# Two of four probability tiles per step turned by VectorE blocks and DMAs through DRAM instead of by TensorE

## The diff under test

The tiles of head groups 0 and 1 are turned by TensorE as before; ScalarE copies tile 0 and VectorE tile 1, into a `PT` with another layout. Tiles 2 and 3 are turned in blocks of 32 by 32 by VectorE into `TD` (`spin`), which one DMA of 128 x 4 pieces of 1 KB writes to DRAM (`hop`) and four DMAs of 128 pieces of 1 KB each read back into `PT`, so that the blocks land on the right partitions. The reciprocals of two tiles are taken in one instruction, the gather of the relative values is done in two halves, and TensorE's products, the next sequence's projections, and VectorE's list are put in another order. The 48 query copies and their GpSimd products come one step later, and are issued between these DMAs.

```diff
+FARC = 2
+MOVES = NROW
...
+HOP = 2 * NCHUNK * QUAD
...
-        PT = sb("PT", [P, SLOTS, NCHUNK, NROW, 2 * P])
+        PT = sb("PT", [P, SLOTS, 2, NROW, NROW, NCHUNK, QUAD])
+        TD = sb("TD", [P, 2, NROW, 2, NCHUNK, QUAD])
...
-        ORM = sb("ORM", [P, NH, BLOCK])
+        ORM = sb("ORM", [P, NH, HALF])
...
+        hop = nc.dram_tensor("hop", [2 * NROW * P, HOP], F32, kind="Internal").ap()
...
+            def write(t):
+
+                sp.wait_ge(S["spun"], 2 * (t + 1))
+                if t > 1:
+                    sp.wait_ge(S["moved_odd" if t % 2 else "moved_even"], 16 * MOVES * (t // 2))
+                sp.dma_start(bass.AP(tensor=hop.tensor, offset=t % 2 * NROW * P * HOP, ap=[[HOP, P], [P * HOP, NROW], [1, HOP]]),
+                             TD[:, t % 2, :, :, :, :].rearrange("p a r c q -> p a (r c q)")).then_inc(S["written"], 16)
+
+            def read(t):
+
+                p = t // 2
+                sp.wait_ge(S["written"], 16 * (t + 1))
+                if p >= SLOTS:
+                    sp.wait_ge(S["ov"], ROUNDS * ((p - SLOTS) // 2 + 1))
+                for g in range(NROW):
+                    sp.dma_start(PT[:, p % SLOTS, t % 2, g, 2:NROW, :, :],
+                                 bass.AP(tensor=hop.tensor, offset=(t % 2 * NROW * P + QUAD * g) * HOP, ap=[[P * HOP, NROW], [HOP, QUAD], [1, HOP]]))\
+                        .then_inc(S["moved_odd" if t % 2 else "moved_even"], 16)
+
+            for t in range(STEPS):
+                b, m = t // NSTEP + 1, t % NSTEP - FIRST_MASK + 1
+                write(t)
+                if b < NB and m == -1:
+                    query_out(b)
+                if b < NB and 0 <= m < MASKS:
+                    query_copies(b, m)
+                read(t)
...
-                    pool.wait_ge(S["inv"], NROW * n + r + 1)
+                    pool.wait_ge(S["inv"], 2 * n + r // 2 + 1)
...
-                            pe.wait_ge(S["pt_act"], 2 * (n - 1)) if n > 1 else None
+                            pe.wait_ge(S["pt_act"], n - 1) if n > 1 else None
                         elif r == 1:
-                            pe.wait_ge(S["pt_dve"], 2 * (n - 1)) if n > 1 else None
+                            pe.wait_ge(S["pt_dve"], n - 1) if n > 1 else None
...
                 pe.wait_ge(S["norm"], NROW * t + r + 1)
-                if r < 2:
-                    pe.wait_ge(S["prob"], NROW * t + r + 3)
-                else:
-                    pe.wait_ge(S["pt_act" if r == 2 else "pt_dve"], 2 * t + 1)
+                pe.wait_ge(S["prob"], NROW * t + r + 3)
...
-                pe.wait_ge(S["pt_act"], 2 * (t + 1))
-                pe.wait_ge(S["pt_dve"], 2 * (t + 1))
+                pe.wait_ge(S["pt_act"], t + 1)
+                pe.wait_ge(S["pt_dve"], t + 1)
+                pe.wait_ge(S["moved_odd" if t % 2 else "moved_even"], 16 * MOVES * (h + 1))
...
+            def gather(k, half):
+
+                pe.wait_ge(S["orm"], P // QUAD * (2 * k + half + 1))
                 for j in range(P // QUAD):
-                    m = pe.matmul(ps[QUAD * j:QUAD * j + HD, 6, 0:ROUNDS * BLOCK], GATHER[:, :],
-                                  seen(ORM[:, j, :], [[HPR * BLOCK, ROUNDS], [1, BLOCK]]), start=False, stop=True, skip_group_check=True)
+                    m = pe.matmul(ps[QUAD * j:QUAD * j + HD, 6, :].rearrange("p (r q) -> p r q", r=ROUNDS)[:, :, HALF * half:HALF * (half + 1)],
+                                  GATHER[:, :], seen(ORM[:, j, :], [[HPR * HALF, ROUNDS], [1, HALF]]), start=False, stop=(half == 1),
+                                  skip_group_check=True)
                 m.then_inc(S["acc"], 1)
...
                 if phase == 1 and k >= 0:
+                    values(k, 0)
+                    gather(k, 0)
+                    values(k, 1)
+                elif phase == 2 and k >= 0:
                     relative_values(4 * k + 2)
                     relative_values(4 * k + 3)
-                elif phase == 2 and k >= 0:
-                    values(k, 1)
-                elif phase == 3 and k >= 0:
-                    values(k, 3)
+                elif phase == 3:
+                    if n < STEPS:
+                        next_piece(n)
+                    if k >= 0:
+                        values(k, 2)
+                        values(k, 3)
+                        gather(k, 1)
                 elif phase == 0:
                     if k >= 0:
                         output(k)
-                    if n < STEPS:
-                        next_piece(n)
-                if 1 <= n <= STEPS:
-                    turn(n, 2)
-                    turn(n, 3)
-                if phase == 1 and k >= 0:
-                    values(k, 0)
-                elif phase == 2 and k >= 0:
-                    values(k, 2)
-                elif phase == 3 and k >= 0:
-                    gather(k)
-                elif phase == 0 and 0 <= k + 1 < BLOCKS:
-                    relative_values(4 * k + 4)
-                    relative_values(4 * k + 5)
+                    if 0 <= k + 1 < BLOCKS:
+                        relative_values(4 * k + 4)
+                        relative_values(4 * k + 5)
...
-                act.wait_ge(S["tr"], NROW * t + r + 1)
-                act.activation(PT[:, t // 2 % SLOTS, :, r, P * (t % 2):P * (t % 2 + 1)],
-                               ps[:, 2 * PAIRS[n % 3][2] + r % 2, :].rearrange("p (c q) -> p c q", c=NCHUNK), ACT.Copy).then_inc(S["pt_act"], 1)
+                act.wait_ge(S["tr"], 2 * t + r + 1)
+                act.activation(seen(PT[:, t // 2 % SLOTS, t % 2, 0, r, 0, 0:1], [[QUAD, NCHUNK], [NROW * NCHUNK * QUAD, NROW], [1, QUAD]]),
+                               ps[:, 2 * PAIRS[n % 3][2] + r, :].rearrange("p (c g q) -> p c g q", c=NCHUNK, g=NROW), ACT.Copy).then_inc(S["pt_act"], 1)
...
-                if 1 <= n <= STEPS:
-                    keep(n, 0)
                 if n < STEPS:
                     exponent(n, 0)
                     exponent(n, 1)
                 if 1 <= n <= STEPS:
-                    keep(n, 2)
+                    keep(n, 0)
...
-            def invert(n, r):
-                dve.wait_ge(S["prob"], NROW * n + r + 1)
-                dve.reciprocal(inv_sum[:, n % 2, r:r + 1], row_sum[:, n % 2, r:r + 1]).then_inc(S["inv"], 1)
+            def invert(n, pair):
+                dve.wait_ge(S["prob"], NROW * n + 2 * pair + 2)
+                both = slice(2 * pair, 2 * pair + 2)
+                dve.reciprocal(inv_sum[:, n % 2, both], row_sum[:, n % 2, both]).then_inc(S["inv"], 1)
 
             def keep(n, r):
 
                 t = n - 1
-                dve.wait_ge(S["tr"], NROW * t + r + 1)
-                dve.tensor_copy(PT[:, t // 2 % SLOTS, :, r, P * (t % 2):P * (t % 2 + 1)],
-                                ps[:, 2 * PAIRS[n % 3][2] + r % 2, :].rearrange("p (c q) -> p c q", c=NCHUNK)).then_inc(S["pt_dve"], 1)
+                dve.wait_ge(S["tr"], 2 * t + r + 1)
+                dve.tensor_copy(seen(PT[:, t // 2 % SLOTS, t % 2, 0, r, 0, 0:1], [[QUAD, NCHUNK], [NROW * NCHUNK * QUAD, NROW], [1, QUAD]]),
+                                ps[:, 2 * PAIRS[n % 3][2] + r, :].rearrange("p (c g q) -> p c g q", c=NCHUNK, g=NROW)).then_inc(S["pt_dve"], 1)
+
+            def spin(n, r):
+
+                t = n - 1
+                dve.wait_ge(S["norm"], NROW * t + r + 1)
+                if r == 2 and t > 1:
+                    dve.wait_ge(S["written"], 16 * (t - 1))
+                dve.transpose(seen(TD[:, t % 2, 0, r - 2, 0, 0:1], [[QUAD, NCHUNK], [2 * NCHUNK * QUAD, NROW], [1, QUAD]]),
+                              PROB[:, t % 2, r, :].rearrange("p (c a k) -> p c a k", c=NCHUNK, a=NROW)).then_inc(S["spun"], 1)
 
...
+                if n % 2 == 1 and n >= 5 and (n - 5) // 2 < HALVES:
+                    own_rows((n - 5) // 2)
+                if 1 <= n <= STEPS:
+                    invert(n - 1, 1)
                 if n < STEPS:
                     greatest(n, 0)
+                    greatest(n, 1)
                 if 1 <= n <= STEPS:
+                    spin(n, 2)
                     keep(n, 1)
                 if n < STEPS:
-                    greatest(n, 1)
+                    greatest(n, 2)
+                    invert(n, 0)
                 if n % 4 == 0 and n >= 8:
                     add_output(n // 4 - 2)
                 if n < STEPS:
-                    invert(n, 0)
                     next_piece(n, 0)
+                    greatest(n, 3)
                 if 1 <= n <= STEPS:
-                    keep(n, 3)
-                if n < STEPS:
-                    greatest(n, 2)
-                    invert(n, 1)
-                    greatest(n, 3)
-                    invert(n, 2)
-                h = (n - 4) // 2 if n % 4 == 0 else (n - 3) // 2
-                if n % 4 < 2 and 0 <= h < HALVES:
-                    own_rows(h)
+                    spin(n, 3)
                 if n < STEPS:
                     next_piece(n, 1)
-                    invert(n, 3)
```

(84 more changed lines are left out.)

## The computation

```python
x = x + linear_attention_block(layernorm(x))
x = x + gated_experts(layernorm(x))
x = x + attention_b(layernorm(x))      # the change acts here
x = x + gated_experts(layernorm(x))

# attention_b: B 4, L 512, H 16, dk 8, MAX_LEN 128
rel_pos = arange(L)[None, :] - arange(L)[:, None] + (MAX_LEN - 1)   # below 0: from the end; above the last: the last
scores = einsum('bhld,bhrd->bhlr', Q, K) * scale + einsum('bhld,lrd->bhlr', Q, rel_k[rel_pos])
attn = softmax(scores, axis=-1)
out = einsum('bhlr,bhrd->bhld', attn, V) + einsum('bhlr,lrd->bhld', attn, rel_v[rel_pos])
out = out.transpose(0, 2, 1, 3).reshape(B, L, D) @ Wo.T + bo
```

## Where the time went without the edit

| what | value |
| --- | --- |
| device time, median of 3 runs | 677.09 us (676.44 to 680.24) |
| the profiled execution's own time | 682.11 us |
| its span in the trace | 680.2 us |
| TensorE busy (matmul) | 588.6 us, 87% of the span |
| VectorE busy | 460.3 us, 68% |
| GpSimd busy | 372.5 us, 55% |
| ScalarE busy | 351.8 us, 52% |
| moved by DMA | 15.80 MB |
| mean granted TensorE clock | 0.954 |

### Its profile

One profiled execution on the slowest core, in us unless ns is written; L12 is line 12 of the kernel. 1 busy time (PEld: TensorE's weight loads), 2 busy tenths in 40 slices (PEclk: granted clock), 3 DMA queues, 4 the chain that ended last, 5 costly groups with the idle time before them and its releaser, 6 DMA issues.

```text
span 680.2 us, 22670 instructions
## 1 busy us (share of the span) xinstructions
PE 588.6 (87%) x9948; PEld 362.8 (53%) x9948; DVE 460.3 (68%) x1007; ACT 351.8 (52%) x802; POOL 372.5 (55%) x366
## 2 busy tenths in 40 slices
PE   5614969939779999999999899999999999999737
PEld 2201424334456656576665667656666776655615
DVE  1799864365778765777776677877677787666263
ACT  3853573313465554556655465565646665555040
POOL 4691380032676766656668565577766666555030
PEclk9777899969999999999999999999999999999977
DMA  7032000000001111000011100101110000000001
GB/s 175 0 91 97 1 4 0 0 1 0 1 1 35 33 47 36 2 5 24 12 49 34 34 3 4 33 18 34 39 28 3 4 3 2 3 3 2 4 0 62
DMA packets 6209, 15.80 MB, mean 23 GB/s; under 512 B 1002, under 2 KB 1064, under 8 KB 5856
## 3 DMA queue, kind: packets, MB, share of 16 engines
q1 hardware_dynamic: 5664, 14.18, 6.7%
q0 software_dynamic: 448, 0.17, 0.6%
HBM read 12.48 MB, written 1.90 MB: 21 GB/s over the span
## 4 chain that ended last, share of the span: by engine, by line
PE 80%; DVE 12%; ACT 4%; issue 3%; DMA 1%; SPq 0%; DVEq 0%
PE ps L552 17%; PE ps L537 13%; PE ps L505 10%; PE ps L593 9%; PE ps L576 7%; PE ps L406 2%; PE ps L602 2%; PE ps L609 2%; PE ps L391 2%; PE ps L423 2%; PE ps L455 2%; PE ps L394 2%; PE ps L460 2%; PE ps L456 2%; DVE QVK L849 1%
## 5 line engine op out<-in xcount | busy, mean ns | idle before, releaser
L371 POOL TENSOR_TENSOR PROB<-PROB,inv_sum 128x512 f32<-128x512 f32 x256 | 262.0, 1040 | 163.0 <-DVE inv_sum L1046 163.0
L795 ACT ACTIVATE PROB<-ps,neg_max 128x512 f32<-128x512 f32 x256 | 174.4, 684 | 92.4 <-DVE neg_max L1042 92.3
L1042 DVE TENSOR_REDUCE neg_max<-ps 128x1 f32<-128x512 f32 x256 | 172.8, 678 | 5.3 <-PE ps L537 3.8
L1052 DVE COPY PT<-ps 128x512 f32<-128x512 f32 x128 | 88.5, 691 | 87.4 <-PE ps L552 84.8
L552 PE MATMUL ps<-ident,PROB 128*128 128x128 f32 x1024 | 139.9, 279 | 3.8 <-DVE PT L1052 1.4
L552 PEld LDWEIGHTS ps<-ident,PROB 128*128 128x128 f32 x1024 | 110.7, 141 | 56.8 <-POOL PROB L371 30.0
L802 ACT ACTIVATE PT<-ps 128x512 f32<-128x512 f32 x128 | 76.0, 594 | 102.6 <-PE ps L552 101.6
L537 PE MATMUL ps<-RK,QR 64*32 64x512 f32 (+11 forms) x2048 | 97.5, 485 | 0.0
L537 PEld LDWEIGHTS ps<-RK,QR 64*32 64x32 f32 x2048 | 31.3, 106 | 56.6 <-issue 53.0
L576 PE MATMUL ps<-PT,RV 128*32 128x64 f32 x3328 | 54.4, 220 | 7.1 <-issue 4.6
L1046 DVE RECIPROCAL inv_sum<-row_sum 128x1 f32<-128x1 f32 x256 | 40.3, 157 | 29.3 <-ACT PROB L795 29.3
(11 more groups left out here) (178 smaller groups left out, 622.0 us busy)
## 6 DMA issues: line engine op xcount, KB each, us to landing
XN<-q_all SPq DMA_DIRECT2D x48, 128.0 KB
RV<-relv_all SPq DMA_DIRECT2D x1, 2560.0 KB, 13.1
WL<-weights_in SPq DMA_DIRECT2D x1, 1060.0 KB, 11.3
X<-x_in SPq DMA_DIRECT2D x4, 256.0 KB, 4.0
out<-X SPq DMA_DIRECT2D x4, 256.0 KB, 2.5
q_all<-QB SPq DMA_DIRECT2D x3, 256.0 KB, 2.0
W<-weights_in SPq DMA_DIRECT2D x1, 708.5 KB, 12.8
RK<-relk_all SPq DMA_DIRECT2D x2, 256.0 KB
```

The lines of the kernel that those rows point to most:

```text
L371: pool.tensor_tensor(prob, prob, inv_sum[:, n % 2, r:r + 1].to_broadcast([P, SEQ]), ALU.mult).then_inc(S["norm"], 1)
L795: act.activation(PROB[:, n % 2, r, :], ps[:, bank_of(n, r), :], ACT.Exp, bias=neg_max[:, n % 2, r:r + 1], accum_out=row_sum[:, n % 2, r:r ...
L1042: dve.tensor_reduce(neg_max[:, n % 2, r:r + 1], ps[:, bank_of(n, r), :], AX_X, ALU.max, negate=True).then_inc(S["max"], 1)
L1052: dve.tensor_copy(PT[:, t // 2 % SLOTS, :, r, P * (t % 2):P * (t % 2 + 1)], ps[:, 2 * PAIRS[n % 3][2] + r % 2, :].rearrange("p (c q) -> p ...
```

## On the chip

Run time went up by 25.5%.

The changed kernel takes 851.74 us (median of 4 runs, 850.64 to 853.22), against 677.42 us of the kernel before on the same chip. The ratio is 1.2547, 95% interval 1.2496 to 1.2598: slower by a quarter.

The account below looks back on a forecast made before the run. TensorE was taken to bound the attention; with VectorE also at about 6 us plus 0.35 us of waiting, a step takes 6.35 us, gaining 0.7 us over some 58 full steps, 40 us: 638 us, range 615 to 690 us.

Parts of the forecast that it names:

- TensorE bounds the attention: In the attention, TensorE sets the end; halving the transposes takes 1.1 us off a 7.1 us step, leaving 6.0 us.
- A block turn costs VectorE 0.65 us: On VectorE, two block turns a step at 0.65 us each, judged by a same-size copy of 0.69; its step is 5.9 us.
- Two engines at about 6 us a step: TensorE and VectorE wait for each other now and then; 0.35 us allowed, making a step 6.35 us.
- 1 MB a step takes 3.5 us: Writes and reads through DRAM in one queue take about 4.6 us a step, within 6.35, so the landing should be hidden.
- The way to the other side: 1 KB pieces at under half the rate make VectorE and TensorE wait: over 7.4 us a step, about 700 us; slower: 0.18.

## Looking back

### Why the prediction was wrong

The main cause of the loss is that the reads of each step ran on 4 of the 16 DMA engines. Each read takes its DRAM side as 4 groups of 32 rows, and for most of a step the DMA share is 0.26 at 85 GB/s. The next write, on all 16 engines, queues behind them on those four, so it lands after 7.3 us, and the one queue issues no further read before that: 9.6 us a step where the kernel before took 7.1. The engines in work were hardly slower, only fewer: 85 GB/s over 4.2 engines is 20 GB/s each, and the burst of a write on all 16, 384 GB/s at a share of 1.08, is 22. With the same reads cut so that the outer count of the DRAM side is 32, and the bytes, the pieces of 1 KB and the order as they were, the kernel took 636.87 us instead of 851.74: 214.9 us less. That each read then went to 32 partitions instead of 128 was not what helped: with the DRAM laid out so that the write had the outer count of 4 and the read, to all 128 partitions, one of 128, the plateau moved to the write (share 0.29 for the writes; 0.97 for the read) and the kernel took 852.42 us. The Trainium skill, in "DMA: Bandwidth & Descriptors", section "Why a DMA increments its semaphore by 16 and not by 1", has the rule: a DMA is spread over the largest number of engines up to 16 that divides the size of the slowest dimension (of those longer than 1) on both sides. For these reads (4 in DRAM, 128 partitions) that gives 4, and the trace agrees: 16 x 0.26 = 4.2. It gives 16 for outer counts of 32 and 32, where the share measured 0.85 with only the reads under way.

- **TensorE bounds the attention, and with half of the transposes gone 1.1 us a step leave its path.** Right, where no transfer holds it up: with the spread reads, and transfers in the first six steps only, the kernel took 606.77 us, TensorE was busy for 98.6 to 99.0 of 100 us, and a step took 6.0 us, as forecast for TensorE alone.
- **A block turn costs VectorE 0.65 us.** Near: it took 0.703.
- **Two engines at about 6 us a step cost 0.35 us of waiting on each other.** Too much: in that kernel the step stayed at 6.0 us. The time forecast, 638 us, is nearly what the kernel with transfers in every step and the reads spread took (636.87 us, 401.1 us or 6.4 us a step from first to last reciprocal), but that is luck: the allowance there went to the transfers, as 30.1 us lie between the two kernels.
- **1 MB a step takes 3.5 us, at 300 GB/s of all engines together, with 1.1 us of fixed time 4.6, and so stays hidden.** This is the step that failed. The rate was not at fault: in stretches with all or nearly all engines in work (shares from 0.82 to 1.08) it was 255 to 384 GB/s, in pieces of 1 KB. What failed is "all engines together": the reads had four, at 85 GB/s, and 512 KB at that rate are 6.2 us instead of 1.75. The sum of 4.6 us a step became 7.3 us of landing and 2.2 us of issuing four reads, which the sum did not have. It fails in part even on 16 engines: with the reads spread, the write landed in 3.4 us, issuing four reads took 1.8 to 2.8 us and a round of the queue 5.9 to 6.4 us, and DMA still had 20% of the chain that ended last, against 1% in the kernel before.
- **The way to the other side: pieces of 1 KB at under half the rate, over 7.4 us a step, about 700 us.** The sign and the waits were named right, the mechanism was not, and the loss was 174.3 us instead of some 23. The kernel in which the reads have 16 engines moves the same pieces and is 6.4% faster than before (ratio 0.9362, 0.931 to 0.9415).
- **What the forecast had no term for: the clock.** TensorE's granted clock fell from 0.954 to 0.850 over the kernel. In one step it stood at 0.50 when TensorE started again after 5.9 us without work. Its busy time stayed at 585.1 us with half of the transposes gone; with the reads spread, fewer waits and a clock of 0.935, it was 527.9 us.

### What to carry to other kernels

Before a DMA's time is taken from bytes and a mean rate, look at its outermost dimension on both sides: a count of 4 there left twelve engines idle here, and a DMA issued behind it on the same queue inherited the wait. Read a busy share as a number of engines, and over stretches of a few microseconds: the 0.36 of a stretch of 100 us looked like ample room and hid stretches of 0.26, four engines full and twelve idle. Where a queue holds a write, its landing and the reads that need it one after another, the sum of these, with each issue (0.5 us a read here), is a floor for the step.

### What the runs showed of the hardware

- A DMA whose DRAM side had an outer count of 4 ran on about four engines in both directions: share 0.26 for reads at 85 GB/s, 0.29 for writes at 101 GB/s. With an outer count of 32 the share was 0.85 (reads), with 128 it was 0.97 (a read) and 0.82 to 1.08 (writes).
- A write of 512 KB in pieces of 1 KB landed in 3.2 us with nothing ahead of it, in 3.4 us behind four reads on 16 engines, and in 7.3 us behind four reads on four.
- Issuing one of the four-engine reads of 128 KB held SyncE's queue for 0.51 us (median), about as long as the write of four times the size on 16 engines (median 0.47 us, 0.36 to 0.74).
- VectorE's block turn of 128x512 float32 from SBUF took 703 ns in the mean from 300 to 797 us, and 695 to 715 ns in all 128 of the kernel.
